# Four banks for the heads, bias rows in steps, value copies on ScalarE, and a norm's scale and shift moved, in a fused attention and FFN layer

## The diff under test

- Heads: four banks in turn instead of two; the twenty operations on the bias rows come one at a time behind evacuations 10 to 29.
- Attention: the values are copied from PSUM by ScalarE, each after the exponentials of its score group, instead of by VectorE.
- Projection: ScalarE's pass over `attn` is dropped. The residual multiplies by the first norm's 1/std and adds in one operation; the norm's shift (-mean/std) is kept in `fsh`, left out of the rows stored in `x2_d` (a constant of a row, which the second norm takes away), and added to the last norm's shift. Both residual halves come before the statistics of the sum. There are four `xh` buffers instead of three, `amix` is split in two tiles, and ScalarE copies the transposes before the first evacuations.
- The first weight tiles of the next stage: one `rawb` tile instead of three is loaded before the last stores.

```diff
 # pe_heads
-                    if g >= 2:
-                        pe.wait_ge(S["cge"], g - 1)
+                    if g >= 4:
+                        pe.wait_ge(S["cge"], g - 3)
...
-                        i = pe.matmul(B[g % 2][:, :], hw[n % RAW_SLOTS][:, kc * 128:(kc + 1) * 128],
+                        i = pe.matmul(B[g % 4][:, :], hw[n % RAW_SLOTS][:, kc * 128:(kc + 1) * 128],
 # v_heads
-        v_proj_bias(ve)
...
+                    i.then_inc(S["cge"], 1)
+                    if 10 <= g < 30:
+                        v_bias_step(ve, g - 10)
 # v_attention (both halves)
-            v_vout(ve, b, 0)
 # s_attention, after the exponentials of group j
+                if j < 2:
+                    sc.wait_ge(S["vg"], b * 2 + j + 1)
+                    sc.copy(vh[:, b, j * 512:(j + 1) * 512], B[j][:, :]).then_inc(S["vge"], 1)
 # v_residual
-            ve.wait_ge(S["f_ap"], i + 1)
-            ve.tensor_tensor(x[:, :], x[:, :], attn[:, h * 2048:(h + 1) * 2048], op=ALU.add).then_inc(S["f_add"], 1)
-            ve.wait_ge(S["f_add"], i + 1)
+            ve.scalar_tensor_tensor(x[:, :], attn[:, h * 2048:(h + 1) * 2048], s[:, 52:53], x[:, :],
+                                    op0=ALU.mult, op1=ALU.add).then_inc(S["f_add"], 1)
+        ve.tensor_scalar(fsh[:, b:b + 1], s[:, 48:49], s[:, 52:53], -1.0,
+                         op0=ALU.mult, op1=ALU.mult).then_inc(S["f_nm"], 1)
+        for h in range(2):
+            ve.wait_ge(S["f_add"], b * 2 + h + 1)
             for k in range(4):
 # v_proj
-                v_f_stats(ve, b, range(0, 4))
+                v_f_stats(ve, b, range(0, 2))
...
-                v_f_stats(ve, b, range(4, 8))
+                v_f_stats(ve, b, range(2, 8))
                 v_stats_end(ve, "f", b, st[b % 2])
-                v_scale(ve, "f", b, st[b % 2])
+                v_f_scale(ve, b)
 # v_last_scales
+        for g in range(4):
+            s, n = jst(g), t * 4 + g
+            ve.wait_ge(S["j_nm"], n + 1)
+            ve.tensor_tensor(s[:, 54:55], s[:, 53:54], fsh[:, n:n + 1], op=ALU.add).then_inc(S["j_sh"], 1)
 # s_proj
-            if b < NB:
-                s_evac(sc, b, 0)
-                s_evac(sc, b, 1)
             if b >= 2:
...
                 s_g_copies(sc, b - 2)
             if b < NB:
-                for fb in range(2, 6):
+                for fb in range(6):
                     s_evac(sc, b, fb)
...
                 s_evac(sc, b, 7)
+                s_sqrt(sc, "f", b, st[b % 2])
             if b > 0:
                 s_g_apply(sc, b - 1, 1)
-            if b < NB:
-                s_sqrt(sc, "f", b, st[b % 2])
-                sc.wait_ge(S["f_nm"], b + 1)
-                for h in range(2):
-                    a = attn[:, h * 2048:(h + 1) * 2048]
-                    sc.activation(a, a, AF.Identity, bias=st[b % 2][:, 53:54],
-                                  scale=st[b % 2][:, 52:53]).then_inc(S["f_ap"], 1)
 # sync_prog, before the last block's stores
                 y_raw1(sy, 0)
                 y_raw1(sy, 1)
-                for n in range(3):
-                    y_raw2(sy, n)
+                y_raw2(sy, 0)
```

More of the change, by code:

```diff
@@ L128, in build_nc @@
     negmax = [sb(f"negmax{i}", [128, NH], F32) for i in range(2)]
+    fsh = sb("fsh", [128, 8], F32)
     rowsum = [sb(f"rowsum{i}", [128, NH], F32) for i in range(2)]
@@ L162, in build_nc, with xh @@
     o_fm = carve("o_fm", O_X, [128, 8 * 1024], BF16).rearrange("p (c t) -> p c t", t=1024)
-    amix = carve("amix", O_X + 16384, [128, 8 * 1024], BF16).rearrange("p (c t) -> p c t", t=1024)
+    amix = [carve(f"amix{t}", O_X + o, [128, 8 * 512], BF16).rearrange("p (c t) -> p c t", t=512)
+            for t, o in enumerate((24576, 16384))]
     attn = carve("attn", O_X + 32768, [128, D], F32)
-    xh = [carve(f"xh{i}", o, [128, 2048], F32) for i, o in enumerate((O_X, O_X + 8192, O_SUM))]
+    xhs = [carve(f"xh{i}", o, [128, 2048], F32) for i, o in enumerate((O_X, O_X + 8192, O_SUM, 49152, O_X + 24576))]
+    def xh(i):
+        return xhs[4 if i % 4 == 3 and i >= 8 else i % 4]
     tm = [carve(f"tm{i}", O_RAW + i * 3072, [128, 1024], BF16) for i in range(4)]
@@ L218, in build_nc @@
              "cg cge vg vge pbu pbc sc mx ex rc pn pt ptc av avc wog woe "
-             "pjg ev f_bn f_ag f_va f_sd f_ri f_nm f_ap f_add g_bn g_ag g_va g_sd g_ri g_nm g_ap gt gtc "
-             "sx sy xa xc xs xac m5 m2 c1 c2 s1 s2 r5 r2 ma mb k1 k2 fa fb f1 f2 si hid hring xd xdc dns dnt dntc j_bn j_ag j_va j_sd j_ri j_nm j_x j_res").split()
+             "pjg ev f_bn f_ag f_va f_sd f_ri f_nm f_add g_bn g_ag g_va g_sd g_ri g_nm g_ap gt gtc "
+             "sx sy xa xc xs xac m5 m2 c1 c2 s1 s2 r5 r2 ma mb k1 k2 fa fb f1 f2 si hid hring xd xdc dns dnt dntc j_bn j_ag j_va j_sd j_ri j_nm j_sh j_x j_res").split()
     S = {n: es.enter_context(nc.semaphore("sem_" + n)) for n in names}
@@ L228, in build_nc @@
     PJS = [es.enter_context(nc.semaphore(f"sem_pj{i}")) for i in range(8)]
-    XH = [es.enter_context(nc.semaphore(f"sem_xh{i}")) for i in range(3)]
-    X2 = [es.enter_context(nc.semaphore(f"sem_x2{i}")) for i in range(3)]
+    XH = [es.enter_context(nc.semaphore(f"sem_xh{i}")) for i in range(4)]
+    X2 = [es.enter_context(nc.semaphore(f"sem_x2{i}")) for i in range(4)]
     R1 = [es.enter_context(nc.semaphore(f"sem_rawa{i}")) for i in range(R1_SLOTS)]
@@ L447, in pe_proj @@
                 for kc in range(8):
-                    i = pe.matmul(B[e % 6][:, :], amix[:, kc, b * 128:(b + 1) * 128], pj[:, fb, kc, :],
+                    i = pe.matmul(B[e % 6][:, :], amix[b // 4][:, kc, (b % 4) * 128:(b % 4 + 1) * 128], pj[:, fb, kc, :],
                                   start=False, stop=(kc == 7))
@@ L657, in v_conv, with v_bias_step @@
         v_conv_out(ve, CC3 - 1)
[L659 to L664, removed]
+    def v_bias_step(ve, m):
+        i, step = m // 5, m % 5
+        c = pbf[0:64, i * 512:(i + 1) * 512]
+        h = pb3[i][0:64, :]
+        if m == 0:
+            ve.wait_ge(PBS, 96)
+        if step > 0:
+            ve.wait_ge(S["pbu"], 4 * i + step)
+        if step == 0:
             ve.tensor_copy(h, c).then_inc(S["pbu"], 1)
-            ve.wait_ge(S["pbu"], 4 * i + 1)
+        elif step == 1:
@@ L667, in v_proj_bias @@
             ve.scalar_tensor_tensor(c, h, biasb[0:64, 56:57], c, op0=ALU.mult,
                                     op1=ALU.subtract).then_inc(S["pbu"], 1)
-            ve.wait_ge(S["pbu"], 4 * i + 2)
+        elif step == 2:
             ve.tensor_scalar(h, c, -1.0, None, op0=ALU.mult).then_inc(S["pbu"], 1)
-            ve.wait_ge(S["pbu"], 4 * i + 3)
+        elif step == 3:
             ve.scalar_tensor_tensor(c, h, biasb[0:64, 57:58], c, op0=ALU.mult,
                                     op1=ALU.add).then_inc(S["pbu"], 1)
-            ve.wait_ge(S["pbu"], 4 * i + 4)
+        else:
@@ L675, in v_proj_bias @@
             ve.tensor_scalar(h, c, -1.0, None, op0=ALU.mult).then_inc(S["pbc"], 2)
     def v_heads(ve):
[L678 to L683, removed]
-        v_proj_bias(ve)
[L685 to L690, removed]
+        for pr, dst, col, scale in ((0, qh, 24, 0.125), (1, kh, 32, None)):
+            for hc in range(8):
+                for t in range(NT):
+                    g = pr * 16 + hc * 2 + t
+                    ve.wait_ge(S["cg"], g + 1)
+                    if pr == 0:
+                        i = ve.tensor_scalar(dst[:, hc, t * 512:(t + 1) * 512], B[g % 4][:, :],
+                                             biasb[:, col + hc:col + hc + 1], scale, op0=ALU.add, op1=ALU.mult)
+                    else:
+                        i = ve.tensor_scalar(dst[:, hc, t * 512:(t + 1) * 512], B[g % 4][:, :],
+                                             biasb[:, col + hc:col + hc + 1], None, op0=ALU.add)
+                    i.then_inc(S["cge"], 1)
+                    if 10 <= g < 30:
+                        v_bias_step(ve, g - 10)
@@ L697, in v_max @@
                       axis=AX.X, negate=True).then_inc(S["mx"], 1)
-    def v_vout(ve, b, hf):
-        ve.wait_ge(S["vg"], b * 2 + hf + 1)
-        ve.tensor_copy(vh[:, b, hf * 512:(hf + 1) * 512], B[hf][:, :]).then_inc(S["vge"], 1)
     def v_norm(ve, b):
@@ L732, in v_attention @@
             v_max(ve, b, 1)
-            v_vout(ve, b, 1)
             if b >= 2:
@@ L756, in v_residual, with v_f_scale @@
     def v_residual(ve, b):
-        s = st2[b % 2]
+        s = st[b % 2]
+        s2 = st2[b % 2]
         for h in range(2):
             i = b * 2 + h
-            x = xh[i % 3]
-            ve.wait_ge(XH[i % 3], 16 * (i // 3 + 1))
-            ve.wait_ge(S["f_ap"], i + 1)
-            ve.tensor_tensor(x[:, :], x[:, :], attn[:, h * 2048:(h + 1) * 2048], op=ALU.add).then_inc(S["f_add"], 1)
-            ve.wait_ge(S["f_add"], i + 1)
+            x = xh(i)
+            ve.wait_ge(XH[i % 4], 16 * (i // 4 + 1))
+            ve.scalar_tensor_tensor(x[:, :], attn[:, h * 2048:(h + 1) * 2048], s[:, 52:53], x[:, :],
[4 more added lines that the diff above has]
```

(59 more changed lines are left out.)

## What the kernel has to compute

```python
def layer(x):                       # x: (2, 4096, 4096) f32
    x = x + layernorm(attn(layernorm(x)))
    x = x + layernorm(ffn(layernorm(x)))
    return x

def attn(x):
    x = conv1d(x, conv_w, width=3) + conv_b          # 4096 -> 3 * 1024
    q, k, v = split(x, 3); blocks of 128 tokens
    qh, kh, vh = q @ wq + bq, k @ wk + bk, v @ wv + bv   # 16 heads of 64
    p = softmax(causal((qh / 8) @ kh.T))
    return ((p @ vh) @ wo + bo) @ proj_w + proj_b    # -> 4096

def ffn(x):                          # 4096 -> 11008 -> 4096, rank-16 LoRA on each
    return lora_mm(silu(lora_mm(x, gate)) * lora_mm(x, up), down)
# layernorm: (x - mean) / sqrt(var + 1e-5), no weights
```

## The kernel as it stood

| what | before |
|---|---|
| median of 3 executions | 4691.61 (4691.23 to 4716.52) |
| the profiled execution, time and span | 4693.84 and 4692.3 |
| spans of the eight cores | 4681.4 to 4692.3 |
| TensorE busy | 4402.3 (94%) |
| VectorE busy | 1857.9 (40%) |
| ScalarE busy | 575.4 (12%) |
| chain that ended last | PE 88%, DMA 4%, DVE 4%, issue 2%, ACT 2% |

### One profiled run, no edit

One profiled execution on the slowest core, in us unless ns is written; L12 is line 12 of the kernel. 1 busy time (PEld: TensorE's weight loads), 2 busy tenths in 40 slices (PEclk: granted clock), 3 DMA queues, 4 the chain that ended last, 5 costly groups with the idle time before them and its releaser, 6 DMA issues.

```text
span 4692.3 us, 57562 instructions; the slowest of 8 cores (4681.4 to 4692.3 us)
## 1 busy us (share of the span) xinstructions
PE 4402.3 (94%) x21157; PEld 1995.5 (43%) x21157; DVE 1857.9 (40%) x3527; ACT 575.4 (12%) x1093; POOL 4.2 (0%) x11
## 2 busy tenths in 40 slices
PE   3899999877799999999999999999899999999995
PEld 2444444333344444444444444444344444344442
DVE  5444444655655555555555545455300000111002
ACT  5200000246301001010010100100000000000001
POOL 0000000000000000000000000000000000000000
PEclk7999999988899999999999999999999999999997
DMA  5244444324444444444444444444656555676655
GB/s 181 81 115 115 115 115 120 110 92 151 149 144 138 145 138 139 142 144 138 142 138 145 141 136 142 140 144 138 199 165 169 167 169 153 185 215 182 183 151 174
DMA packets 255181, 685.82 MB, mean 146 GB/s; under 512 B 25398, under 2 KB 33718, under 8 KB 244022
## 3 DMA queue, kind: packets, MB, share of 16 engines
q1 hardware_dynamic: 241484, 641.29, 46.2%
q10 hardware_dynamic: 13424, 40.85, 2.2%
HBM read 625.94 MB, written 56.10 MB: 145 GB/s over the span
## 4 chain that ended last, share of the span: by engine, by line
PE 88%; DMA 4%; DVE 4%; issue 2%; ACT 2%; DVEq 0%; SPq 0%; ACTq 0%
PE bank L505 25%; PE bank L557 24%; PE bank L298 14%; PE bank L479 6%; PE bank L490 6%; PE bank L484 6%; DMA hring<-dn_s 3%; PE bank L448 2%; PE bank L318 1%; DVE st L621 1%; PE bank L382 1%; PE bank L512 1%; PE bank L274 1%; DVE xh L763 0%; ACT tm L1033 0%
## 5 line engine op out<-in xcount | busy, mean ns | idle before, releaser
L505 PE MATMUL bank<-xln,usb 128*128 128x512 bf16 x5504 | 1202.0, 379 | 1.3 <-DVE usb L867 1.3
L505 PEld LDWEIGHTS bank<-xln,usb 128*128 128x128 bf16 x5504 | 538.5, 98 | 650.9 <-issue 1.8
L557 PE MATMUL bank<-hid1g,hring 128*128 128x512 bf16 x2752 | 609.8, 380 | 18.6 <-DMA hring<-dn_s 18.6
L557 PE MATMUL bank<-hid0g,hring 128*128 128x512 bf16 x2752 | 609.5, 381 | 11.6 <-DMA hring<-dn_s 11.6
L935 DVE COPY ffn<-bank 128x512 bf16<-128x512 bf16 x64 | 27.2, 425 | 1122.7 <-PE bank L577 1122.7
L557 PEld LDWEIGHTS bank<-hid1g,hring 128*128 128x128 bf16 x2752 | 266.9, 98 | 341.5 <-issue 30.0
L557 PEld LDWEIGHTS bank<-hid0g,hring 128*128 128x128 bf16 x2752 | 267.8, 98 | 333.4 <-issue 20.3
L298 PE MATMUL bank<-vt,raw 128*128 128x512 bf16 x1536 | 364.1, 380 | 2.2 <-ACT vt L967 2.2
L298 PE MATMUL bank<-vt,gsum 128*128 128x512 bf16 x1536 | 363.3, 379 | 0.0
L865 DVE TENSOR_TENSOR usb<-rawb 128x512 bf16<-128x512 bf16 x344 | 145.5, 423 | 463.5 <-DMA rawb<-gu_s 279.9
L479 PE MATMUL bank<-sx,rawa 128*128 128x512 bf16 x1376 | 326.0, 380 | 1.0 <-DVE sx L778 1.0
(11 more groups left out here) (129 smaller groups left out, 2752.7 us busy)
## 6 DMA issues: line engine op xcount, KB each, us to landing
hring<-dn_s SPq DMA_DIRECT2D x640, 256.0 KB, 2.7
rawb<-gu_s SPq DMA_DIRECT2D x258, 512.0 KB, 3.6
rawa<-gu_s SPq DMA_DIRECT2D x172, 512.0 KB, 5.0
raw<-conv_s SPq DMA_DIRECT2D x192, 384.0 KB, 3.2
rawb<-gu_s SPq DMA_DIRECT2D x86, 544.0 KB, 4.6
hid_d<-hstage ACTq DMA_DIRECT2D x43, 512.0 KB, 2.8
xw<-xs SPq DMA_DIRECT2D x9, 2048.0 KB, 8.7
xh<-xs SPq DMA_DIRECT2D x16, 1024.0 KB, 6.5
```

Source lines behind the costliest of these rows:

```text
L505: m = pe.matmul(bank[:, :], u2(n, quad)[:, k * 128:(k + 1) * 128], rhs[:, 4 * i + k, :], start=(i == 0 and k == 0), stop=False)
L557: i = pe.matmul(B[dc % 2][:, :], w[:, ti * 128:(ti + 1) * 128], hch(t, k), start=(k == 0), stop=False)
```

## Expected

TensorE was taken to set the end almost everywhere, the change acting where it waits, between 811 and about 1230 us. Terms 12 + 8 + 43 + 3 - 1 = 65 us off 4691.6 gave 4627 us, range 4604 to 4645.

## On the chip

Change in run time: -1.3%.

The changed kernel takes 4638.93 us (median of 4, 4637.47 to 4641.17) against 4693.39 us for the kernel before, measured beside it: a ratio of 0.9873, 95% interval 0.9852 to 0.9894, or 54.5 us less. The profiled execution took 4640.27 us, its longest core spans 4638.7 us. In some executions of any kernel one die shows a lower clock and takes longer; ratios leave these out, and an experiment given without a ratio has one execution that is free of it.

What follows compares the result with a forecast made beforehand.

Steps and rivals of the forecast that it cites:

- 12 us for the heads: Heads: bias steps behind evacuations and four banks remove the 10.3 us k-evacuation stall and some slow clock, about 12 us.
- 8 for attention: Attention: sixteen value copies, 11.0 us, move from VectorE to ScalarE; TensorE's own work stops the gain at about 8 us.
- 43 for the projection: Projection: both ScalarE passes dropped and copies put first, blocks fall from 27 to 20.5 us, giving 43 us.
- 3 for a shorter last residual: After the projection's blocks: the shorter last residual was to win about 3 us.
- 1 lost at the end: Very end of the kernel: four small additions were to cost about 1 us.
- seven blocks at 6.2 us: Projection: seven blocks were each to win 6.2 us, together 43.
- about 9: Between 811 and about 1230 us: TensorE's waits on ScalarE's transposed-norm copies, 42.4 us in six stalls of about 9.
- about equally bound: Projection after the change: VectorE and TensorE (15.6 us a block plus transposes) about equally limit a block, expected at 20.5 us.
- TensorE's own 63 us: Attention: TensorE's 63 us of work in the 78 us stretch was to stop the gain at about 8 us.
- The way to a slower kernel: Copies lengthen projection blocks to about 29 us and late weight loads stall the next stage: about 4705 us, chance 0.03.

## Afterwards

### Why the prediction was right, and where its steps were not

The main cause of the outcome is ScalarE's pass over the projection's output, which the change drops. With the pass alone put back into the changed kernel, the projection went from 156.6 us back to 194.4, against 195.2 before: all but 0.8 us of the stage's gain, and 38 of the 54 us in all. The dropped pass does not do it alone: with the transposes' copies put back behind the first two evacuations, and still no pass, the stage took 173.1 us.

*The size.* The forecast was 4627 us, 65 less; 4639 was measured, 54 less, and the range of 4604 to 4645 held it. The terms were 12 us for the heads (measured 11.0), 8 for attention (1.4), 43 for the projection (38.6), 3 for a shorter last residual (3.4 between the projection and the gate matmuls, but not from that) and 1 lost at the end (about 1.2).

*The projection* was right by period and wrong by count. A block was to go from 27 to 20.5 us, and seven blocks were to win 6.2 us each (27 less 20.5 is 6.5). In the kernel before, the first copy of a block's transposes began at 1048.60, 1075.47, 1102.55, 1129.75, 1157.00 and 1182.59, 26.8 us apart; after, the last five blocks took 103.1 us, 20.6 each. The step that failed is "seven blocks at 6.2 us": the list of waits had six stalls, since the first two blocks have no transposes to wait for, and six times 6.2 is 37. Nor were they "about 9" each: 42.4 us in six is one stall of 9.0 and five of 6.7.

*What sets the new block* was argued wrongly. The prediction had VectorE and TensorE "about equally bound" at 20.5. But in the blocks of 20 us VectorE is busy 16.0 and TensorE 17.6, so neither busy time gives the period, and that 20.5 came so close is in part luck. The bound is a loop through ScalarE's queue, from the last evacuation through statistics, norm and copies to TensorE's matmuls. Three runs show it. Unused work of 5.1 us a block on ScalarE at the pass's old place, for which nothing waits, brought the projection back to 194.0. With the copies put behind the first two evacuations, and still no pass, it took 173.1; its chain of waits has the residual between the statistics and the copies. And the pass put back behind the copies left 225.5 us from the first projection matmul to the first gate matmul, against 193.4 without the pass and 231.4 with it ahead of them: there the residual waits for it, and a second loop over VectorE closes. So the new order was worth 0.8 us with the pass and 16.5 without it: the parts of the change need each other. What the fourth input buffer and the residual halves ahead of the statistics add was not tested apart.

The Trainium skill says of ScalarE and VectorE that their execution queues are strictly first in, first out (Perfetto Trace Analysis, Tensor Engine Instruction). The run with the unused work agrees: copies whose input was ready stood behind it, and TensorE waited 7.4 to 7.9 us for them in each of the six blocks.

*Between the projection and the gate matmuls* 3 us were forecast for a shorter last residual, and 3.4 came, but by luck: with the pass and the plain residual put back, this stretch still took 37.0 us, against 36.8 in the changed kernel and 40.2 before. The trace of the kernel before has two waits here that the changed one does not have (985 to 1240 us):

```profile
DVE sx L773 <- DMA x_d<-xh: 9.9, 1, 9.9
...
PE bank L479 <- DVE sx L778: 1.5, 1, 1.5
```

VectorE waited for the stores of the residual rows ahead of the sums `sx` that the first gate matmuls read, and TensorE then waited for these sums. The changed kernel moves that wait behind the sums in `v_up`, an edit that the listing of the change leaves out. How the 3.4 us divide between it and the other edits was not tested.

*Attention* is the term that was wrong: 8 us were taken, 1.4 came. The step was to let VectorE's lost work count until "TensorE's own 63 us" of a 78 us stretch stops it. Of those 15 us of slack, 7 lay in the run-out of the last two blocks, and the five steady blocks had 1.4 each, as the busy time of these two stretches of the kernel before shows:

```profile
899.71:946.38 46.67, 39.77 (x343) 20.13 (x341) 43.09 (x61) 28.81 (x161) 0.00 (x0) 1.00 0.01 1
946.38:964.12 17.74, 10.79 (x100) 6.24 (x98) 13.58 (x17) 8.81 (x50) 0.00 (x0) 0.78 0.00 1
```

Of the 1.38 us that two value copies took in each block, only 0.31 stood on the chain of waits of the kernel before in its steady blocks, and the block fell by 0.23. The rest became waiting on VectorE, as its waits in the changed kernel show (876 to 951 us; before, the same two were 3.0 and 1.3 us):

```profile
DVE o_fm L729 <- PE bank L373: 10.4, 13, 1.3
...
DVE negmax L708 <- PE bank L339: 8.0, 5, 1.7
```

VectorE's queue held the normalisation behind an addition that waits for TensorE, and TensorE's next transposes wait for the normalisation. With these two VectorE operations swapped, and nothing else, the stretch fell from 74.9 to 70.4 us and the block from 9.13 to 8.5; the time of the whole kernel does not show these 4.5 us. VectorE's busy share there, 92% (43.09 of 46.67), looks like a bound by throughput; it was a loop of two queues with little slack.

*The heads* came as forecast, but not by both means alike. With four banks and the bias rows in one piece again, TensorE waited 5.8 us and the stage took 71.6 us, against 63.6 with the steps and 74.6 before: the banks won 3.0 and the steps 8.0 on top of them (the steps with two banks were not run). The Trainium skill advises using all eight PSUM banks (Perfetto Trace Analysis, Matmul Optimizations); here two more banks bridged a part of a VectorE block of some 12 us, not all of it: TensorE's wait behind it went from 10.3 to 5.8 us.

*The way to a slower kernel* did not come about. It was to be that the copies ahead of the evacuations lengthen the block and that the weight loads, now later, stall the next stage. The copies' new place shortened the block, and the next stage starts 3.4 us sooner after the last projection matmul.

### What to carry to other kernels

In a stage where no engine is full, write down each engine's queue for one block and look for the loop that runs through them. An operation that stands in that loop costs time even if nothing reads its result: here 5.1 us of unused work a block cost 37.4 us over the six blocks that have the loop. An operation moved out of one loop can close another, as the pass did behind the copies. Moving work off the busiest engine pays only as far as that work is on the loop; swapping two operations in a queue can pay more (4.5 us of the stage against 1.4 in attention here). Count the blocks that have the stall, not the blocks.

### What the runs showed of the hardware that was not expected

TensorE's stalls cost more than their length. In the kernel before, after 8.6 us without a matmul, the granted clock was 0.50, the lower of the two levels (1.2 of 2.4 GHz), through the transposes and the start of the next group of matmuls, and full again somewhere between 5 and 8 us after work began. With the pass put back, the first 16 matmuls behind such a stall took 5.47 us, a later group 3.56. After the shorter stalls of 6.7 us it was the same (0.50 from 1076.50 to 1081.00). The busy time by stretch of the kernel before shows the first, from the idle stretch on (the clock is the third number from the end):

```profile
1041.00:1049.60 8.60, 0.00 (x0) 0.00 (x0) 5.06 (x9) 7.42 (x9) 0.00 (x0) 0.54 0.75 244
1049.66:1052.00 2.34, 2.34 (x18) 1.62 (x18) 2.34 (x2) 2.01 (x3) 0.00 (x0) 0.50 0.52 74
1052.10:1054.60 2.50, 2.50 (x9) 0.85 (x8) 2.40 (x5) 0.59 (x1) 0.00 (x0) 0.50 0.89 259
1054.60:1057.20 2.60, 2.60 (x11) 0.98 (x9) 2.04 (x6) 0.59 (x1) 0.00 (x0) 0.85 0.98 391
1057.60:1061.00 3.40, 3.40 (x18) 1.45 (x16) 0.79 (x2) 0.98 (x2) 0.00 (x0) 1.00 0.08 34
```

In the changed kernel TensorE's longest gap in a projection block is 2.1 to 2.6 us, and some blocks kept the full clock through it (1.00 in the blocks of 20.0 us) while others did not (0.84 and 0.92 in those of 21.6). The eight cores differ with it: the projection took 153.4 us on two cores, 156.6 to 157.8 on four and 161.3 on two, where it had been 194.4 to 195.2 on all before; the granted clock of 990 to 1148 us was 0.97, 0.96 and 0.92 on a core of each kind. The Trainium skill describes bursts of matmuls that start at the lower clock after each gap (TensorE: Matmul & The Clock Gate, HAM oscillation — how this bites in real kernels). The rows of the kernel before agree; in the changed kernel only some blocks do so.
